# One opening for both kinds of core, with the branch moved behind it

## What was changed

The opening (statistics, normalization and transposes of row tiles 0 to 3, and the products of weight pieces 0 and 1) is one program for both kinds. Each engine reads its kind first, marks a place with a hint for the branch to come, jumps over a number of words that never run (their branch is on kind 2), runs the opening, and only then branches to its kind's program. ScalarE reads its kind after it has normalized tiles 0 and 1. The order of the opening on VectorE, ScalarE and GpSimd is a little different. SyncE asks for row tiles 0 to 3 at once. Row tiles 4 to 8 are asked for by GpSimd's queue, at places of their own between the weight pieces, and no longer by SyncE when a weight piece has landed. FIRST's weight pieces come in another order. The identity for the transposes travels within the constants. The statistics of some row tiles are taken one or two blocks later. The slots of xnt are counted in another way. In chunks with r, tile 7's transposes stand behind the v product.

```diff
+LEAD = 3
+POOL_ROWS = range(TPC, N_ROWS)
...
+PE_WORDS, DVE_WORDS, ACT_WORDS, POOL_WORDS = 231, 55, 42, 49
...
     def xnt_slot(self, c):
-        return c - self.n_warm if c >= self.n_warm else self.n_main + c % 2
+        return c if c < MAX_MAIN else c - self.n_main
 
     def tiles(self):
         return TPC * self.n_chunk
+
+    def stats_tiles(self, slot):
+
+        return [t for t in range(TPC, self.tiles())
+                if tr_slot(t) - self.near.get(t, LEAD) == slot]
...
-FIRST = Half(0, 5, 2, 3, 6, KV[0:3] + R[0:1] + KV[3:4] + R[1:2] + KV[4:6] + R[2:3] + KV[6:8] + R[3:4],
-             [2, 4, 6, 7, 7], list(range(12, 38, 2)) + [44, 52, 60], [32, 36],
+FIRST = Half(0, 5, 2, {4: 2, 5: 2, 6: 2, 7: 2, 8: 1, 9: 2}, 6,
+             KV[0:2] + R[0:1] + KV[2:3] + R[1:2] + KV[3:5] + R[2:3] + KV[5:7] + R[3:4] + KV[7:8],
+             list(range(12, 38, 2)) + [44, 52, 60], [32, 36],
              [(m, ob) for m in range(3) for ob in range(NB)], first_rest())
-SECOND = Half(5, 3, 3, 3, 2, KV + R, [1, 2, 3, 4, 5],
+SECOND = Half(5, 3, 3, {8: 2}, 2, KV + R,
...
-    d_cst = nc.dram_tensor("cst", [P, N_CST], F32, kind="ExternalInput").ap()
-    d_identb = nc.dram_tensor("identb", [P, P], BF16, kind="ExternalInput").ap()
+    d_cst = nc.dram_tensor("cst", [P, N_CST + P // 2], F32, kind="ExternalInput").ap()
...
-    s_ident = sb("s_ident", [P, P], BF16)
+    s_cst = sb("s_cst", [P, N_CST + P // 2], F32)
+    s_ident = s_cst[:, N_CST:].bitcast(BF16)
...
+    def tensor_opening(e):
         def spin(count):
             for _ in range(count):
                 mm = e.matmul(pk[0][:], wst[0][:, 0:P], wst[0][:, 0:CH],
                               start=True, stop=True)
             return mm
 
-        def transposes(t, bank, upper):
-            e.wait_ge(a_norm, t + 1)
+        rows = xnt[0]
+        e.wait_ge(v_warm, 1)
+        e.wait_ge(q_x[0], 16)
+        spin(8)
+        e.wait_ge(q_cst, 16)
+        transpose_tile(e, 0, head_bank[0], head_bank[0])
+        spin(3).then_inc(t_warm, 1)
+        transpose_tile(e, 1, head_bank[1], head_bank[1])
+        spin(3)
+        e.wait_ge(v_xnt, 2)
+        e.wait_ge(q_w[0], 16)
+        block_product(e, pk[0], w_kvr, 0, rows, 0, HC)
+        transpose_tile(e, 2, head_bank[2], head_bank[2])
+        block_product(e, pv[0], w_kvr, D, rows, 0, HC)
+        e.wait_ge(q_w[1], 16)
+        block_product(e, pk[1], w_kvr, W_POS, rows, 0, HC)
+        e.wait_ge(v_xnt, 1)
+        transpose_tile(e, 3, head_bank[3], last_head_bank)
+        block_product(e, pv[1], w_kvr, W_POS + D, rows, 0, HC)
+        e.wait_ge(a_head, 1)
+        e.wait_ge(v_xnt, TPC)
+        block_product(e, pk[0], w_kvr, 0, rows, HC, CH).then_inc(t_k, 1)
+        block_product(e, pv[0], w_kvr, D, rows, HC, CH).then_inc(t_v, 1)
+        block_product(e, pk[1], w_kvr, W_POS, rows, HC, CH).then_inc(t_k, 1)
+        block_product(e, pv[1], w_kvr, W_POS + D, rows, HC, CH).then_inc(t_v, 1)
...
-                    if n == LATE:
-                        transposes(LATE, pm[:].bitcast(BF16), pm[:].bitcast(BF16))
+                    if n == LATE and m < 0:
+                        transposes(LATE, pm[:].bitcast(BF16))
                     e.wait_ge(v_kv, n - 1)
                     product(pv[n % 2], w_kvr, kv * W_POS + D, rows).then_inc(t_v, 1)
+                    if n == LATE and m >= 0:
+                        transposes(LATE, pm[:].bitcast(BF16))
...
+        e.memset(wst[0][:, 0:CH], 0.0).then_inc(v_warm, 1)
+        e.memset(carry[:], 0.0).then_inc(v_zero, 1)
+        row_stats(e, FIRST, 0)
+        row_stats(e, FIRST, 1)
+        row_stats(e, FIRST, 2)
+        keep_first(0)
+        row_stats(e, FIRST, 3)
         keep_first(1)
-        stats(3)
         keep_first(2)
         keep_first(3)
...
+    def scalar_first(e):
+        e.wait_ge(g_half, 1)
+        e.activation(s_warm[:], s_half[:], AF.Exp)
+        normalize_tile(e, FIRST, 0)
+        e.wait_ge(q_cst, 16)
+        e.activation(s_expd[:], s_cst[:, C_TDEC:C_TDEC + 8], AF.Exp).then_inc(a_expd, 1)
+        e.activation(s_eu[:], s_cst[:, C_TFIR:C_TFIR + 8], AF.Exp).then_inc(a_consts, 1)
+        normalize_tile(e, FIRST, 1)
+
+    def scalar_opening(e):
+        for t in range(2, TPC):
+            normalize_tile(e, FIRST, t)
+        e.wait_ge(t_tr, TPC)
+        e.copy(transposed(FIRST, TPC - 1, 0, NB // 2),
+               head_bank[TPC - 1].rearrange("p (d t) -> p d t", t=P)[:, 0:NB // 2]
+               ).then_inc(a_head, 1)
+        e.wait_ge(v_neg, 1)
+        e.activation(s_dec[:], s_expd[:], AF.Exp).then_inc(a_consts, 1)
...
+        rows_landed(e, half, N_ROWS - 1)
+        for t in range(N_ROWS, half.tiles()):
             before = half.rows_before(t)
-            if before is None:
-                e.wait_ge(q_w[half.x_after[t - TPC]], 16)
-            else:
-                e.wait_ge(a_norm, max(before, t - LOOKAHEAD) + 1)
-                e.wait_ge(q_x[half.rows_at(t)], 16 * half.rows_use(before))
+            e.wait_ge(a_norm, max(before, t - LOOKAHEAD) + 1)
+            rows_landed(e, half, before)
             load_rows(e, t, half.rows_at(t))
...
     def gpsimd_opening(e):
-        e.memset(s_half[:], -0.5).then_inc(g_half, 1)
         e.wait_ge(g_half, 1)
         e.wait_ge(q_x[0], 16)
         load_w(e, 0)
         scale_and_shift(e, 0)
+        scale_and_shift(e, 1)
         load_w(e, 1)
-        scale_and_shift(e, 1)
         load_w(e, 2)
         scale_and_shift(e, 2)
+        scale_and_shift(e, 3)
+
+    def gpsimd_first_loads(e):
         load_w(e, 3)
-        scale_and_shift(e, 3)
-        for i in range(4, N_W):
+        load_w(e, 4)
+        load_w(e, 5)
+        load_rows(e, 4, 4)
+        load_w(e, 6)
+        load_rows(e, 5, 5)
+        load_w(e, 7)
+        load_w(e, 8)
+        load_rows(e, 6, 6)
+        load_w(e, 9)
+        load_rows(e, 7, 7)
+        load_w(e, 10)
+        load_w(e, 11)
+        load_rows(e, 8, 8)
+
+    def gpsimd_second_loads(e):
+        load_rows(e, 4, 4)
+        load_w(e, 3)
+        load_rows(e, 5, 5)
+        load_w(e, 4)
+        load_rows(e, 6, 6)
+        load_w(e, 5)
+        load_rows(e, 7, 7)
+        load_w(e, 6)
+        load_w(e, 7)
+        load_rows(e, 8, 8)
+        for i in range(NB, N_W):
             load_w(e, i)
...
+    def kind_ahead(e):
+        kind = e.to_reg(e.partition_id() % 2)
+        return kind, e.mark_branch_hint_location(kind)
+
+    def skip_words(e, kind, count):
+        with e.If_eq(kind, 2):
+            for _ in range(count):
+                e.wait_ge(v_warm, 1)
+
     def newest():
         return bass.BassInstruction(list(nc.all_instructions())[-1])
 
-    def either(e, program):
-        with e.If(e.partition_id() % 2 == 1):
+    def either(e, program, kind, ahead=None):
+        with e.If_ne(kind, 0):
+            if ahead is not None:
+                newest().branch_hint(ahead)
             end = e.mark_branch_hint_location()
             program(e, SECOND)
         newest().branch_hint(end)
@@ -752,33 +822,42 @@
     with nc.Block() as block:
         @block.tensor
         def _(e):
-            either(e, tensor_program)
+            kind, ahead = kind_ahead(e)
+            skip_words(e, kind, PE_WORDS)
+            tensor_opening(e)
+            either(e, tensor_program, kind, ahead)
 
         @block.vector
         def _(e):
-            either(e, vector_program)
+            kind, ahead = kind_ahead(e)
+            skip_words(e, kind, DVE_WORDS)
+            vector_opening(e)
+            either(e, vector_program, kind, ahead)
             vector_ending(e)
 
         @block.scalar
         def _(e):
             e.dma_start(out=s_cst[:], in_=d_cst).then_inc(q_cst, 16)
-            e.dma_start(out=s_ident[:], in_=d_identb).then_inc(q_ident, 16)
-            either(e, scalar_program)
+            scalar_first(e)
+            kind, ahead = kind_ahead(e)
+            skip_words(e, kind, ACT_WORDS)
+            scalar_opening(e)
+            either(e, scalar_program, kind, ahead)
 
         @block.sync
         def _(e):
-            load_rows(e, 0, 0)
-            load_rows(e, 1, 1)
-            e.wait_ge(q_x[0], 16)
-            load_rows(e, 2, 2)
-            load_rows(e, 3, 3)
-            either(e, sync_program)
+            for t in range(TPC):
+                load_rows(e, t, t)
+            either(e, sync_program, e.to_reg(e.partition_id() % 2))
             sync_ending(e)
 
         @block.gpsimd
         def _(e):
+            e.memset(s_half[:], -0.5).then_inc(g_half, 1)
+            kind, ahead = kind_ahead(e)
+            skip_words(e, kind, POOL_WORDS)
             gpsimd_opening(e)
-            either(e, gpsimd_program)
+            either(e, gpsimd_program, kind, ahead)
```

More of the change, by code:

```diff
@@ L38, with __init__ @@
 W_POS = 2 * D
+PE_WORDS, DVE_WORDS, ACT_WORDS, POOL_WORDS = 231, 55, 42, 49
 class Half:
-    def __init__(self, n_warm, n_main, transfers_from, lead, ring_from, weights, x_after, mix_slots,
```

(125 more changed lines are left out.)

## What the kernel has to compute

```python
xn = _layernorm(x, axis=-1)
k, v = xn @ Wk.T, xn @ Wv.T; r = sigmoid(xn @ Wr.T)
kv = k * v                       # per feature, over the 4096 positions:
# wkv = state + exp(time_first) * kv_t ; state = exp(-exp(time_decay)) * state + kv_t
s = (r * wkv) @ Wo.T
g = silu(sum_j weights[j] * (xn @ W[ids[j]].T + b[ids[j]]))   # 8 of 32 adapters
x = x + s * g
```

## The kernel as it stood

| | |
|---|---|
| time, median of 3 | 391.21 us |
| profiled execution, its own time | 391.0 us |
| its span, slowest core (core 1, odd) | 389.4 us |
| spans of the odd cores 1, 3, 5, 7 | 389.4, 387.7, 386.0, 387.9 us |
| spans of the even cores 0, 2, 4, 6 | 386.7, 387.2, 387.7, 385.9 us |
| TensorE busy, core 1 | 372.9 us (96%) |
| VectorE, ScalarE, GpSimd busy, core 1 | 254.5, 131.8, 66.4 us |
| core 1, 18 to 24 us: TensorE busy, granted clock | 6.00 us, 0.72 |
| core 1, 40 to 50 us: TensorE busy, granted clock | 8.09 us, 1.00 |
| core 0, 0 to 18 us: TensorE busy, granted clock | 6.96 us, 1.00 |

### Profiler output for the unedited kernel

The page is one execution under the profiler, slowest core; times in us unless marked ns, Lnnn a source line. Parts: engine busy times, 40 slices in busy tenths (PEclk is TensorE's granted clock), DMA queues, the critical chain, the costliest instruction groups (busy, mean ns, idle before and its releaser), DMA issues.

```text
span 389.4 us, 6376 instructions; the slowest of 8 cores (385.9 to 389.4 us)
## 1 busy us (share of the span) xinstructions
PE 372.9 (96%) x1918; PEld 171.9 (44%) x1918; DVE 254.5 (65%) x428; ACT 131.8 (34%) x180; POOL 66.4 (17%) x131
## 2 busy tenths in 40 slices
PE   2699899999999999999999999999999999999996
PEld 0374344444444444444444444444444444444443
DVE  2457788778778778777877887667666633444334
ACT  1432554543443443444235333332222322211221
POOL 1542324123223222222122121101000000000000
PEclk9989999999999999999999999999999999999999
DMA  4999999959879859979658507893900155455522
GB/s 120 234 170 224 218 230 255 236 122 189 151 171 203 178 108 215 190 133 196 124 106 161 114 1 136 168 244 103 197 21 0 55 145 157 148 146 163 149 95 85
DMA packets 32150, 59.01 MB, mean 152 GB/s; under 512 B 17904, under 2 KB 18160, under 8 KB 29808
## 3 DMA queue, kind: packets, MB, share of 16 engines
q0 software_dynamic: 4320, 25.17, 36.5%
q1 hardware_dynamic: 11664, 29.37, 23.6%
q10 hardware_dynamic: 16128, 4.03, 7.6%
HBM read 73.50 MB, written 6.29 MB: 205 GB/s over the span
## 4 chain that ended last, share of the span: by engine, by line
PE 86%; DMA 8%; DVE 2%; POOL 1%; issue 1%; ACT 1%; DVEq 0%; POOLq 0%; ACTq 0%; SPq 0%
PE pv L292 35%; PE pk L292 25%; PE pk L390 11%; PE pr L292 11%; DMA w_kvr<-w 4%; DMA xbuf<-x 3%; PE pm L305 2%; DMA outr<-x 2%; PE pt L286 1%; DVE s_st L420 1%; ACT xn L563 1%; POOL s_rstd L694 1%; POOL s_nmr L697 0%; DVE y_sb L545 0%; POOL s_vep L691 0%
## 5 line engine op out<-in xcount | busy, mean ns | idle before, releaser
L292 PE MATMUL pk<-xnt,w_kvr 128*128 128x512 bf16 (+1 forms) x528 | 121.9, 374 | 4.2 <-DMA w_kvr<-w 4.1
L292 PE MATMUL pv<-xnt,w_kvr 128*128 128x512 bf16 (+1 forms) x528 | 122.2, 375 | 0.0
L484 DVE TENSOR_TENSOR_SCAN y_sb<-s_dec,carry,kv_sb 128x512 f32<-128x512 f32 x64 | 82.2, 1285 | 5.1
L292 PEld LDWEIGHTS pk<-xnt,w_kvr 128*128 128x128 bf16 x528 | 49.9, 98 | 64.9 <-issue 12.5
L292 PEld LDWEIGHTS pv<-xnt,w_kvr 128*128 128x128 bf16 x528 | 52.0, 99 | 58.9
L477 DVE TENSOR_TENSOR kv_sb<-k_sb,pv 128x512 f32<-128x512 f32 x64 | 44.0, 687 | 41.2 <-PE pv L292 39.6
L594 ACT COPY k_sb<-pk 128x512 f32<-128x512 f32 x64 | 37.4, 585 | 76.9 <-PE pk L292 76.8
L390 PE MATMUL pk<-xnt,w_m 128*128 128x512 bf16 x192 | 45.4, 379 | 0.0
L292 PE MATMUL pr<-xnt,w_kvr 128*128 128x512 bf16 x192 | 45.4, 379 | 0.0
L292 PE MATMUL pv<-outr,w_o 128*128 128x512 bf16 (+1 forms) x192 | 44.5, 375 | 0.0
L626 ACT ACTIVATE k_sb<-pk,s_bias 128x512 f32<-128x512 f32 x24 | 16.5, 688 | 62.4 <-PE pk L390 62.4
(11 more groups left out here) (55 smaller groups left out, 187.5 us busy)
## 6 DMA issues: line engine op xcount, KB each, us to landing
wst<-wsel POOLq DMA_DIRECT2D x16, 1024.0 KB, 9.6
outr<-x SPq DMA_DIRECT2D x20, 512.0 KB, 7.6
w_kvr<-w POOLq DMA_DIRECT2D x12, 512.0 KB, 20.8
xbuf<-x SPq DMA_DIRECT2D x12, 512.0 KB, 8.9
xbuf<-xt SPq DMA_DIRECT2D x24, 256.0 KB, 3.5
yt<-kv_sb SPq DMA_DIRECT2D x12, 256.0 KB, 2.3
yt<-y_sb SPq DMA_DIRECT2D x11, 256.0 KB, 2.3
w_o<-wo POOLq DMA_DIRECT2D x2, 1024.0 KB, 13.6
```

Of the source, the lines that this page charges most:

```text
L292: mm = e.matmul(bank[:, lo:hi], weights[:, base + db * P: base + (db + 1) * P], moving[:, db * CH + lo: db * CH + hi], start=(db == 0), st ...
L484: e.tensor_tensor_scan(out=y_sb[n % 2][:, 1:1 + CH], data0=s_dec[:, eb:eb + 1].broadcast_to((P, CH)), data1=kv_sb[n % 2][:], initial=carry ...
```

## A guess before measuring

In the first 55 us the matrix engine waits for transfers, an odd core being slowest: 391.2 - 1.0 - 1.7 - 0.3 = 388.2 us. Predicted 388.3 us, between 386.0 and 391.8.

## Measured

Run time went up by 2.1%.

The changed kernel takes 399.09 us (median of 4 runs, 397.79 to 401.34), beside 391.45 us for the kernel before (4 runs). The ratio is 1.0211, 95% interval 1.0186 to 1.0237: it is slower by about 8 us.

What follows compares the result with a forecast made beforehand.

Steps and rivals of the forecast that it cites:

- The gain of 1.0 us at the first product: Slowest odd core's opening: asking for four row tiles at once fills a transfer hole, returning about 1 of 2.15 us wait.
- The gain of 1.7 us from the later waits for weights: Same odd core, waits at 43.54 and 48.91 us: row tile 8 behind the last block's weights saves 1.7 of 1.91 us.
- The clock term of 0.3 us: First products, 18 to 24 us: shorter idle time ahead lets them run faster than at clock 0.72; 0.3 us counted.
- The strongest way to the other side: Branch near 24 us: words not there in time cost up to 5.2 us on one kind's engines, 395 us; slower 0.16.

## Looking back

### Why the prediction was wrong

It forecast 388.3 us, between 386.0 and 391.8, and 0.70 for faster; measured were 399.1 us. Two delays that it left out made the loss, and the gains that it counted did not come even without them: with both delays taken away the kernel took 391.6 us, as long as the kernel before.

**The main cause, which it left out: ScalarE reads the core number in the middle of the opening.** The prediction put the price of that read at nothing, without a reason. The read is two loads, and ScalarE stood idle over them. They took 4.6 to 7.9 us at about 15 us; row tile 2 was normalized at 21.9 us instead of 16.8 on core 0, and TensorE waited 2.6 to 5.7 us for it on every core. This is the line of core 0 in the kernel before:

```profile
16.75 1.24 ACT L563 ACTIVATE xn<-outr,s_nmr,s_rstd 128x1024 bf16<-128x1024 f32 x1 [0.98 <-POOL s_nmr L697]
```

With the read, and the jump over 42 words behind it, put back at the front, the kernel took 394.4 us, ratio 1.0074 and not 1.0211: about 5.4 of the 8 us (3.9 us by the medians alone). A table load of 1.28 us between row tiles 1 and 2 went with them, so the read and the table load share this gain. With one more such read added to the kernel before, and nothing else, it took 392.8 us, ratio 1.0055: the read alone costs 2.2 us there.

The read is not dear because it is late. At the front, at 1.5 us, ScalarE's pair of loads took 3.6 to 6.8 us, about as long; only nobody waited for it. The trace of the kernel before had the price as well, where it cost nothing: GpSimd's pair on core 0, 6.4 us,

```profile
L745 POOLq TENSOR_LOAD <-partition_id_ptr x1: 3161/3161/3161, 23.6 to 23.6; - x1
L745 POOLq TENSOR_LOAD <-partition_id x1: 3210/3210/3210, 26.8 to 26.8; - x1
```

and SyncE's pairs at 6.2 to 8.2 us, 3.8 to 7.9 us. The Trainium skill, "Runtime: NRT & Kernel Launch", section "The ~15µs preamble/postamble breakdown", puts the register loads ahead of a kernel at about 1.3 us together and calls that one round trip to HBM for a few words. The pair of loads in these kernels took 1.4 us at best and 8.4 us at most; the measurement decides.

**Second, also left out: GpSimd's start.** GpSimd now jumps over 49 words that never run before it asks for weights. It saw the first row tile at about the same time as before (5.4 us on core 0) and issued the first weight transfer 5.5 us later, at 10.9 us, where it had needed 0.5 us. It also makes the scale and shift for ScalarE, so tiles 0 and 1 moved too. Taking out the words and the jump, on top of the early read, brought the ratio from 1.0074 to 1.0011 (0.9986 to 1.0036), about 2.5 us. Why the stop comes behind the semaphore wait and not at the jump itself is open.

**The gain of 1.0 us at the first product**, from a hole in the transfers that four early row tiles would fill, did not come. The hole at 7.5 us was filled, as forecast, but a new one opened at 11.2 us, since nobody asked for weights; the first product came at 18.9 us and not at 17.95. With the two delays taken away it does come earlier, at 16.3 us on the same core, and then TensorE waits 2.0 us for the second weight piece.

**The gain of 1.7 us from the later waits for weights**, which a new order of the transfers was to take away, was no gain of the new order. They did vanish in the changed kernel, but there the products ran 4 to 9 us late and the weights had that time to arrive. With the delays taken away the waits came back: 2.0 us and 0.7 us on core 1, and 12.5 us on the four odd cores together, where the kernel before had 9.1 us. The extra read in the kernel before made the two later waits of core 1 vanish as well, with no change of the order at all. The step that failed is that a wait for transfers was counted as time that an earlier start and a new order give back. On core 1 of the kernel before the share of the transfers was 1.0 or more in every stretch from 18 to 60 us, which fits with earlier products that meet weights not there yet (columns: stretch, its length, TensorE busy, clock, share of the transfers, GB/s):

```profile
18.00:24.00 6.00, 6.00 (x48) 0.72 1.01 152
24.00:30.00 6.00, 5.94 (x45) 1.00 1.00 195
30.00:40.00 10.00, 9.86 (x53) 1.00 1.04 227
40.00:50.00 10.00, 8.09 (x50) 1.00 1.02 216
50.00:60.00 10.00, 9.33 (x55) 1.00 1.03 236
```

**The clock term of 0.3 us**, a gain from shorter idle time ahead of the first products, had the wrong sign. The idle times grew, and the lower level came to more of the products: on core 0 the granted clock was 0.72 from 24 to 30 us after 3.65 us of idle TensorE, and two groups of narrow products took 1.71 and 1.91 us and not 1.03 us. The term was also sized too small: a group at the lower level took 0.88 us more, not 0.5. With the two delays taken away all eight groups on core 1 took 1.03 or 1.04 us, where the first three had taken 1.32, 1.91 and 1.21 us in the kernel before, and the kernel was no faster for it.

**The strongest way to the other side**, a dear branch in the middle of the opening, was seen rightly and named at about the right size, up to 5.2 us: TensorE's branch took 4.9 to 6.1 us on the even cores and at most 0.3 us on the odd ones. But it was wrong as to the engines, as VectorE, ScalarE and GpSimd passed theirs in under 0.1 us, and wrong as to its weight. It makes the even cores wait 2.9 to 4.2 us, and yet over the four runs their mean span is only 0.7 us above that of the odd ones (395.9 and 395.2 us), as the odd cores are late by the read and by GpSimd as well, and as TensorE's waits for weights on core 0, 3.5 us before, are gone. Moved to the front the branch took 6.6 to 8.0 us and the kernel was no faster (ratio 1.0037 against 1.0028). The Trainium skill, "Runtime: NRT & Kernel Launch", section "Instruction fetch mechanics", says that a taken branch to words that are not yet loaded waits for their fetch. On TensorE the even cores, which take the branch, and the odd cores, which fall through, agree with that; the taken branches of the other three engines show no such wait in the changed kernel.

### What to carry to other kernels

Read what a branch needs (a core number, a flag) at the very front, where no work waits for it; the read is not shorter there, but the same read placed "where there is time" between two pieces of work holds up everything behind it. Look for the price of such a step in the trace you have, also where it costs nothing. Before a wait for a saturated stream of transfers is counted as a gain, ask whether that stream ends any earlier. Look at what an engine feeds: a stop on GpSimd, busy for 12% of the time in the changed kernel, holds both the weights and the normalization.

### What was not expected of the hardware

- A load of one register from memory took 0.45 us at best (ScalarE of core 7 in the kernel before, at 5.2 us) and 5.7 us at most (GpSimd of core 0, at 23.7 us, in the kernel before with one more read). At 1.5 us it took up to 4.6 us, so an early load need not be short.
- TensorE's taken branch took 2.4 us (core 6, with ScalarE's read early and GpSimd's unrun words taken out) to 8.0 us (core 4, with the branch at the front). What sets its time was not separated.
- With 49 jumped words on GpSimd the first weight transfer followed the landing of row tile 0 by 2.6 to 5.5 us in the changed kernel, and by up to 7.3 us with ScalarE's read early; without the words by 0.5 to 0.6 us. Behind the jumps over 55 words on VectorE and 42 on ScalarE work began within 1 us (core 6).
- A branch's own record need not show the stop that it brings: in the kernel before VectorE's taken branch on core 0 is down as 0.07 us at 5.2 us, and VectorE's first work starts at 8.72 us, waiting for nothing that the profile shows.
- ScalarE's table was loaded again behind its jump (1.28 us at 20.6 us on core 0), where the kernel before had no load between row tiles 1 and 2.
